# The up and gate weights of a chunk in two loads of 64 partitions, in three buffers instead of two

**Profile.** How to read it: one execution, slowest core, us unless ns; L and a number is a source line. 1 busy time by engine, 2 the same in 40 slices (tenths; PEclk the granted TensorE clock), 3 DMA queues, 4 the chain that set the end, 5 groups by cost and what they waited for, 6 DMA issues and landing times.

```text
span 2658.4 us, 159495 instructions
## 1 busy us (share of the span) xinstructions
PE 2534.4 (95%) x69538; PEld 1986.8 (75%) x69538; DVE 1875.2 (71%) x7064; ACT 1061.8 (40%) x3613; POOL 1126.7 (42%) x2952
## 2 busy tenths in 40 slices
PE   7788987879999999999999999999999999999999
PEld 3334343458887888888888888888888888888888
DVE  5656666546667787887778787778777877778622
ACT  5465554443333333333333333333333333333333
POOL 3313121013333555455455545545554555455454
PEclk9899999999999999999999999999999999999999
DMA  4100000010112333333233333323332333232244
GB/s 174 41 18 18 18 2 2 2 34 30 50 50 68 98 95 98 95 93 101 85 104 95 93 95 95 99 84 99 95 94 87 109 93 97 87 92 88 91 147 132
DMA packets 146187, 209.41 MB, mean 79 GB/s; under 512 B 16464, under 2 KB 86352, under 8 KB 145232
## 3 DMA queue, kind: packets, MB, share of 16 engines
q1 hardware_dynamic: 144336, 195.01, 23.6%
q10 hardware_dynamic: 1152, 4.19, 0.4%
HBM read 185.51 MB, written 13.63 MB: 75 GB/s over the span
## 4 chain that ended last, share of the span: by engine, by line
PE 72%; DVE 3%; POOL 1%; issue 1%; ACT 1%; DMA 0%; DVEq 0%; POOLq 0%; ACTq 0%
PE ps L1286 27%; PE ps L1321 25%; PE ps L1336 12%; PE ps L1298 6%; PE ps L1310 2%; POOL hidf L978 1%; DVE turn_n L1167 0%; DVE fresh L1180 0%; DVE turn L1170 0%; DVE hcur L1182 0%; DVE hcur L1185 0%; DVE npre L1173 0%; DMA w<-in_w 0%; ACT cand L1074 0%; DVE h L1183 0%
## 5 line engine op out<-in xcount | busy, mean ns | idle before, releaser
L1286 PE MATMUL ps<-whh,hcur 128*32 128x128 f16 x49152 | 789.4, 220 | 22.7 <-DVE hcur L1185 11.7
L1286 PEld LDWEIGHTS ps<-whh,hcur 128*32 128x32 f16 x49152 | 694.7, 97 | 142.8 <-DVE hcur L1185 119.3
L1321 PE MATMUL ps<-hb,w 128*128 128x256 f16 x6400 | 782.1, 273 | 0.7 <-DMA w<-in_w 0.7
L1321 PEld LDWEIGHTS ps<-hb,w 128*128 128x128 bf16 x6400 | 602.6, 98 | 96.8 <-DMA w<-in_w 1.4
L970 POOL COPY hb<-hcur 128x32 f16<-128x32 f16 x512 | 169.8, 332 | 663.2 <-DVE hcur L1185 663.2
L1067 ACT ACTIVATE r<-ur 128x16 f32<-128x16 f32 x512 | 110.6, 216 | 826.9 <-DVE ur L1161 826.9
L1336 PE MATMUL ps<-hid,w 128*128 128x256 f16 x3200 | 428.4, 273 | 2.2 <-POOL hid L990 1.8
L1336 PEld LDWEIGHTS ps<-hid,w 128*128 128x128 bf16 x3200 | 312.3, 98 | 39.7 <-issue 3.0
L978 POOL TENSOR_TENSOR hidf<-up 128x256 f32<-128x256 f32 x400 | 291.8, 730 | 97.9 <-POOL hid L990 50.1
L990 POOL TENSOR_TENSOR hid<-hidf,hid 128x256 f16<-128x256 f32 x400 | 268.8, 672 | 62.7 <-ACT hid L1063 62.7
L1158 DVE STREAM_TRANSPOSE turn<-ps 128x128 f32<-128x128 f32 x512 | 161.8, 316 | 180.3 <-PE ps L1286 171.0
(11 more groups left out here) (162 smaller groups left out, 3037.6 us busy)
## 6 DMA issues: line engine op xcount, KB each, us to landing
w<-in_w SPq DMA_DIRECT2D x400, 256.0 KB, 2.7
w<-in_w SPq DMA_DIRECT2D x400, 128.0 KB, 2.7
gi_scratch<-gis SPq DMA_DIRECT2D x72, 128.0 KB, 1.7
spare<-gi_scratch SPq DMA_DIRECT2D x36, 128.0 KB, 2.7
gi<-gi_scratch SPq DMA_DIRECT2D x36, 128.0 KB, 2.8
x2T<-in_xT SPq DMA_DIRECT2D x4, 1024.0 KB, 7.4
out<-xo ACTq DMA_DIRECT2D x8, 512.0 KB, 4.2
stage<-in_W_hh SPq DMA_DIRECT2D x3, 1024.0 KB, 5.4
```

What stands on the lines that cost most here:

```text
L1286: mm = pe.matmul(ps[j * COLS:(j + 1) * COLS, bank, 0:P], hcur[:, k], whh[:, s, k, at:at + P], start=(k + s == 0), stop=(k == KT - 1 and s ...
L1321: mm = pe.matmul(ps[:, UB[u], w * TOK:(w + 1) * TOK], w13[:, u, w, k], hb[:, f % 2, s, k].rearrange("p b t -> p (b t)"), start=(w + k + s ...
```

**Timings so far.**

- time, median of 3 runs: 2664.43 us (2659.36 to 2669.05)
- profiled execution: 2660.29 us, span 2658.4 us
- TensorE matmul busy: 2534.4 us, 95%
- TensorE weight load busy: 1986.8 us, 75%
- VectorE busy: 1875.2 us, 71%
- ScalarE busy: 1061.8 us, 40%
- GpSimd busy: 1126.7 us, 42%
- DMA, mean: 79 GB/s, 209.41 MB

**Reference program.**

```
x = x + attention(interpolate(x, cond), wq, wk, wv, wo)      # x: 4 x 512 x 512
hs = GRU(cond, inputs = x over 512 time steps, W_ih, W_hh, b_ih, b_hh)
# per step: r = sigmoid(i_r + h_r); z = sigmoid(i_z + h_z)
#           n = tanh(i_n + r * h_n); h = (1 - z) * n + z * h
scores = sigmoid(hs @ gate_w.T)              # 16 experts, the best 2 of each token
y = mlp(hs, sw1, sw2, sw3)                   # shared, hidden size 704
for e in range(16):                          # hidden size 352 each
    y = y + mlp(hs, w1[e], w2[e], w3[e]) * dw[:, e]
# mlp(x) = (silu(x @ w1.T) * (x @ w3.T)) @ w2.T
out = x + y
```

**Patch.** The buffer `w13` has three places instead of two. A chunk's load is issued as two, partitions 0 to 63 and partitions 64 to 127. The first half waits until the chunk that had the place is done with its up (`up_done`); the second half waits for the middle of the following chunk's up (a new semaphore `up_half`, which the last matmul of w=0 increments). SyncE issues the first half, then the `w2` load, then the second half. TensorE waits for both halves ahead of a chunk.

```diff
--- before.py
+++ after.py
@@ -24,7 +24,7 @@
 CREDIT = 1
 COLS, HALFC = 32, 16
 GIS = 4
-HIDS, W2S = 10, 12
+HIDS, W2S, W13S = 10, 12, 3
 UP, DOWN = 8, 4
 
 ALU = mybir.AluOpType
@@ -812,7 +812,7 @@
         npre = sb("npre", [P, KT, B], F32)
         cand = sb("cand", [P, KT, B], F32)
         fresh = sb("fresh", [P, KT, B], F32)
-        w13 = sb("w13", [P, 2, 2, KT, P], BF16)
+        w13 = sb("w13", [P, W13S, 2, KT, P], BF16)
         w2 = sb("w2", [P, W2S, D], BF16)
         owner = sb("owner", [P, NCH - SCH, P], BF16)
         dwT = sb("dwT", [P, TOK], F16)
@@ -841,13 +841,13 @@
         xs_hi, xs_lo, g_done, g_out = sem("xs_hi"), sem("xs_lo"), sem("g_done2"), sem("g_out")
         gi_sent = [sem("gi_sent%d" % n) for n in range(GIS)]
         primed = sem("primed")
-        w13_in, w2_in = [sem("w13_in0"), sem("w13_in1")], [sem("w2_in%d" % n) for n in range(W2S)]
+        w13_in, w2_in = [sem("w13_in%d" % n) for n in range(W13S)], [sem("w2_in%d" % n) for n in range(W2S)]
         h_ready, r_done, z_done, n_done = sem("h_ready"), sem("r_done"), sem("z_done"), sem("n_done")
         r_turned, z_turned, n_turned, n_scaled = sem("r_turned"), sem("z_turned"), sem("n_turned"), sem("n_scaled")
         ur_ready, uz_ready, n_ready, gates_set, kept, z_added = (
             sem("ur_ready"), sem("uz_ready"), sem("n_ready"), sem("gates_set"), sem("kept"), sem("z_added"))
         r_ready, z_ready, cand_ready, copied = sem("r_ready"), sem("z_ready"), sem("cand_ready"), sem("copied")
-        up_done, weighed, down_done = sem("up_done"), sem("weighed"), sem("down_done")
+        up_half, up_done, weighed, down_done = sem("up_half"), sem("up_done"), sem("weighed"), sem("down_done")
         wsb_done = sem("wsb_done")
         sg_done, up1_done, up2_done, hidf_done, hid_hi, hid_lo = (
             sem("sg_done"), sem("up1_done"), sem("up2_done"), sem("hidf_done"), sem("hid_hi"), sem("hid_lo"))
@@ -920,9 +920,13 @@
                 sp.wait_ge(h_ready, (blk - 1) * TB + 1)
                 sp.dma_start(gi[blk % 2][:, m].rearrange("p b t -> p (b t)"), gi_dram[blk, :, m]).then_inc(gi_in[blk % 2], 16)
 
-            def w13_load(n):
-                need(sp, up_done, n - 1)
-                sp.dma_start(w13[:, n % 2], a["w13"][n % NCH].rearrange("p (w k i) -> p w k i", w=2, k=KT)).then_inc(w13_in[n % 2], 16)
+            def w13_load(n, part):
+                if part == 0:
+                    need(sp, up_done, n - W13S + 1)
+                else:
+                    need(sp, up_half, n - W13S + 2 if n >= W13S else 0)
+                at = slice(part * P // 2, (part + 1) * P // 2)
+                sp.dma_start(w13[at, n % W13S], a["w13"][n % NCH][at].rearrange("p (w k i) -> p w k i", w=2, k=KT)).then_inc(w13_in[n % W13S], 16)
 
             def w2_load(n):
                 need(sp, down_done, n - W2S + 1)
@@ -931,14 +935,17 @@
             def chunks(f):
                 for c in range(NCH):
                     n = f * NCH + c
-                    if n + 2 < NBLK * NCH:
-                        w13_load(n + 2)
+                    if n + W13S < NBLK * NCH:
+                        w13_load(n + W13S, 0)
                     w2_load(n)
+                    if n + W13S < NBLK * NCH:
+                        w13_load(n + W13S, 1)
                     if c % 4 == 2 and f + 2 < NBLK:
                         gi_load(f + 2, c // 4)
 
-            w13_load(0)
-            w13_load(1)
+            for n in range(W13S):
+                for part in range(2):
+                    w13_load(n, part)
             for j in range(M3, GATES):
                 send_gates(j)
             for n in range(GIS):
@@ -1313,16 +1320,16 @@
 
             def up(f, c):
                 n, u = f * NCH + c, c % 2
-                pe.wait_ge(w13_in[u], (n // 2 + 1) * 16)
+                pe.wait_ge(w13_in[n % W13S], (n // W13S + 1) * 32)
                 need(pe, up1_done, n - 1)
                 for w in range(2):
                     for k in range(KT):
                         for s in range(2):
-                            mm = pe.matmul(ps[:, UB[u], w * TOK:(w + 1) * TOK], w13[:, u, w, k],
+                            mm = pe.matmul(ps[:, UB[u], w * TOK:(w + 1) * TOK], w13[:, n % W13S, w, k],
                                            hb[:, f % 2, s, k].rearrange("p b t -> p (b t)"),
                                            start=(w + k + s == 0), stop=(k == KT - 1 and s == 1), skip_group_check=True)
-                        if w == 1 and k == KT - 1:
-                            mm.then_inc(up_done, 1)
+                        if k == KT - 1:
+                            mm.then_inc(up_done if w else up_half, 1)
                         yield
 
             def down(f, c):
```

**After the run.** New time over old: 0.9972, so close to no change.

The kernel after takes 2657.66 us (median of 20 runs, 2652.14 to 2661.48), the one before beside it 2664.98 us (20 runs, 2659.36 to 2669.47). The ratio is 0.9972, with a 95% interval of 0.9965 to 0.9979. That is 7.3 us less, inside the range that was given and just within 0.3%, but clear of the scatter, and more than the 0.7 us that the forecast could see to gain.

A forecast was written before the change was run, and what follows sets the result against it. The prediction took TensorE's stream of matmuls, not the weights, to bound the kernel. It summed 2664.4 - 0.7 (waits for loads) + 0 (added issues) to about 2664 us, with a range of 2656 to 2672.

The forecast's parts named there:

- TensorE's stream of matmuls is the bound, not the weights: Where the change acts, matmuls bind: TensorE busy 496.04 of 500 us half way through, at granted clock 1.00.
- What can be removed is the 0.7 us of waits for loads: Up matmuls wait for a load in two places, 0.7 us in all, 0.03% of the time; only this can go.
- the scan's serial chain: Half way through, part of TensorE's time not busy is the scan's serial chain, which the loads are no part of.
- A load is in time by 0.8 us: Last block, two buffers: a load has 3.49 us against 2.7 us from issue to landing.
- The lead of 5.24 us for the second half: Last block, three buffers: first half gets 6.11 us, second half about 0.87 us less, 5.24 us.
- Added are 400 issues on an idle queue, at no cost: SyncE's 400 more issues and a semaphore increment on an existing matmul add 0 us; bytes unchanged.
- The way to a slower time: 64-partition loads taking 5.4 us delay the last block's 50 chunks some 0.5 us each, about 2690 us; given little chance.

The follow-up runs named there:

- its schedule's second trace: Kernel before with w13 allocated three places but only two used; 2666.41 us against 2665.14, ratio 0.9998 (0.9989 to 1.0007).

**Why the prediction was right in its range and wrong in its sum.**

**The main cause.** The two loads of a chunk, 256 KB of up and gate weights and 128 KB of down weights, went out back to back, and TensorE's own instruction loads got late behind them. The scan uses up instructions fastest: its 96 matmuls and 96 weight loads of a step take 1.5 us, where an up has 16 of each in 1.75 us. There TensorE stopped for 0.1 to 1.3 us at a time, and each stop ended 2.18 to 3.16 us after an instruction load began. The change holds half of the up weights back by half a chunk. With whole loads in three places, and only the w13 load moved half a chunk away from the w2 load, the kernel took 2658.66 us against 2665.72, a ratio of 0.9970, as good as the change's 0.9972. With the change's halves and places but both halves issued together it took 2665.98 us, a ratio of 0.9999. So with three places the spacing alone makes the gain, and the halving is not needed. Spacing with two places was not run.

**"TensorE's stream of matmuls is the bound, not the weights."** Half true. TensorE was busy 496.04 of 500 us before and 496.96 after, at a granted clock of 1.00 in both, so the clock gave nothing. But the stream itself was disturbed by the loads' traffic. With no w13 loads behind the first three chunks the kernel took 2649.74 us against 2665.14, so the loads cost 15.4 us in all, and the change saves about half of it. The gaps account for that cost (pauses of over 60 ns beyond the usual step between two matmuls of one scan step, summed). From the first router matmul to the end, four traces of kernels whose loads go out together took 1829.7 us on average and had gaps of 13.6 us in the scan; without the w13 loads it was 1816.1 us and 0.4 us, 13.6 us less time and 13.2 us less gaps.

**"What can be removed is the 0.7 us of waits for loads."** This is the step that failed. It took the waits put down to a load for all that loads cost. The other cost stood in the same list of TensorE's waits before, under "issue":

```profile
PE ps L1286 <- issue: 3.9, 9, 1.1
```

This list names pauses of the matmuls from 0.15 us up. In 835 to 2505 us, pauses of the weight loads in the scan were 21, of 7.5 us in all, against one of 0.2 us without the w13 loads; with the shorter ones counted, the gaps are the 10.6 us of the trace before. The prediction gave them no term; of what was left idle it named the scan's serial chain alone. The waits for loads themselves were a small term: with three places and whole loads they were gone, and the ratio was 0.9993 (0.9985 to 1.0002), about 2 us less and at most 4.

**"A load is in time by 0.8 us."** True of the median landing of 2.7 us, not of all. In the last block before, landings ran from 2.5 to 3.6 us against a lead of 3.5 us, and beside the scan up to 4.3 us, so the up matmuls' idle time before loads was short but real. The third place ends it; it is worth little. The lead of 5.24 us for the second half was put too high: it waits not for a down alone but for a down and half an up, 0.87 + 0.87 us. In the last block after, the first halves were issued 6.2 us ahead of their up in the median and the second halves 4.4 us. That is still ample, so this slip cost nothing.

**"Added are 400 issues on an idle queue, at no cost."** True with the lead that three places give. With two places and both halves issued together the kernel took 2679.14 us against 2665.14, ratio 1.0049: TensorE's loads of up weights into its array then waited 8.1 us in 20 places for a load from memory, in 835 to 2505 us. SyncE's issue of a whole load took 0.33 us, each half 0.47 us:

```profile
L925 SPq DMA_DIRECT2D w<-in_w x400: 327/328/432, 574.9 to 2644.0; - x134
```

```profile
L929 SPq DMA_DIRECT2D w<-in_w x800: 465/466/1590, 578.4 to 2644.3; - x160
```

**The way to a slower time,** a half load that takes twice as long to land, did not come: the first halves landed in 2.7 us in the median, the second halves in 2.6 us, a whole load before in 2.7 us.

**The time.** 2657.66 us lies in the range of 2656 to 2672 and within 0.3%, 6.3 us below the forecast of 2664. The range held because it was as wide as the scatter of the runs, not because the sum was right. That the change stayed within 0.3% was luck as well: the ratio is 0.9972, and its interval (0.9965 to 0.9979) reaches beyond that limit.

**What the traces cover.** They are single executions, and one differs from the next by as much as the effect. Of the four kernels whose loads go out together from a lead that suffices or nearly so (before, third place allocated only, three places with one load, three places with halves together) the stretch from the first router matmul to the end took 1827.4, 1829.4, 1832.0 and 1830.1 us, 1829.7 on average; of the two with the loads apart 1824.9 and 1826.0, 1825.5 on average. That is 4.3 us of the 7.3. The gaps in the scan, 13.6 us against 9.8 on average, are 3.8 us of it. An instruction load counts as late from TensorE's reaching the matmul at which the same load begins without the w13 loads. The trace of the kernel before alone, with 75 instruction loads late by over 0.5 us, cannot be told from the one after with 74; its schedule's second trace has 106.

**Open.** Which load begins late is told by what else is outstanding. In the three traces with whole loads going out together, 178 of 398 instruction loads were over 0.5 us late when both weight loads of a chunk were outstanding, and 53 of 489 when neither was. Measured against the earliest place of the same load in the other traces, 24 were over 0.5 us late without the w13 loads and 99 to 165 with them. Their own transfer was no longer, 1.05 us without the w13 loads and 0.99 to 1.07 us with them, so they wait before it begins. In what queue, or for what, was not tried.

The Trainium skill, "Runtime: NRT & Kernel Launch", section "Instruction fetch mechanics", says that instructions come in blocks of 16 KiB by a DMA queue of the sequencer's own. The trace agrees: 547 loads, 8.96 MB. By the same section "ifetch is hidden"; here not all of it was, at gaps of 9 to 19 us in each trace with w13 loads, and the measurement decides.

**What to carry to other kernels.**

A pause of TensorE under "issue" in the middle of a run of small matmuls, with no semaphore near, may be a lack of instructions (here pauses of up to 1.3 us); set the records of the instruction queue beside it. Before buying a deeper buffer, look at what else goes out at the same moment: here moving one of two loads by half a chunk was worth all of the gain, and a third place without that nothing clear of the scatter (ratio 0.9993, 0.9985 to 1.0002). To know what a stream of loads costs, take it out once, since the waits put down to it (0.7 us here) can be a small part (15.4 us).

**What the runs showed of the hardware.**

- TensorE's instruction loads begin late while weight loads are outstanding. With 256 KB and 128 KB loads going out back to back, 178 of 398 began over 0.5 us late when both were outstanding, 58 of 331 with one, and 53 of 489 with none.
- TensorE went on at the earliest 2.18 us after an instruction load began, and 2.48 us in the median of 325 gaps; the load's own transfer took about 1.0 us of that. In 324 of the 325 the gap stood 39 to 112 matmuls behind the place where that load begins without w13 loads, less than one load's worth of 254 instructions (each matmul comes with a weight load).
- A load of 64 partitions of 2 KB was not cheaper to issue here than one of 128: 0.47 us against 0.33 us on SyncE's queue.
